# Eight-core layer kernel: weight loads in parts among the copies of v, split first loads, norms fused into the shifted rows, cap as a two-element scan

## Chip, cores, metric

One Trainium2 chip; the program runs on all 8 cores, one batch element each, and the cores exchange nothing. Times are device microseconds of the slowest core. Engines: PE = TensorE, DVE = VectorE, ACT = ScalarE, POOL = GpSimd, SP = SyncE, which here only issues DMAs.

## What is computed

x has shape (8, 256, 128), in fp32. `F` is a stack of six layers of local attention and feed-forward, `M` is a memory that is updated once for each of 256 rows.

```python
x = x + 0.5 * F(layernorm(x))
x = x + M(layernorm(x))
x = x + 0.5 * F(layernorm(x))

def F(x):                                   # six layers
    for i in range(6):
        x = attn(shift(x), Wqkv[i], q_scale[i], k_scale[i], Wo[i]) + x
        x = ffn(shift(x), ...) + x          # LayerNorm, W1, gelu gate, W2
    # shift: the upper 64 channels move down by one row
    # attn: 16 heads of 64, l2-normed q and k, rotary, windows of 32 with one look back

def M(x):                                   # k: 64 features, v: 128
    k, v, q = phi(Wk xn), Wv xn, phi(Wq xn)             # xn = rmsnorm(x), phi = elu + 1
    for t in range(256):
        surprise = norm(v[t] - k[t] @ Mem)
        Mem = ln(Mem + eta * surprise * outer(k[t], v[t]))  # over all 64 x 128
    return x + Wout (q @ Mem)
```

## The kernel before

**Layout.** Channels lie on the 128 partitions, the 256 rows along the free dimension. Everything is written out by hand for each engine, with semaphores; the order of the code is the order of each engine's queue. There is no planner.

**Stacks and slots.** `F` runs twice ("stacks"). A layer is cut into two halves of 128 rows, so a stack has 12 streams. The engines walk through slots: in a slot the stream `p` is projected (q, k, v in six fills of 512 columns, L910, then rotated on DVE, L1278 and L1282, summed on POOL, L1445, transposed, L925), the stream `a = p - 1` attends (scores L948, exponentials L1145, product with v L978, output L997, norm), and the stream `f = a - 1` runs its feed-forward part. A slot lasts about 19.9 us.

**v and its copies.** ACT writes the projected v into `v_rows` (L1109). SP copies it, 32 rows by 32 rows, into the windows of `v` (`place_values`, L848): 16 DMAs for the first half of a layer, 14 for the second, in two groups that wait for the two fills of v. The product with v in the next slot (L978) waits for all of them. SP also loads the weights, in the same queue and in program order: `load_projection` (scales, L824, and all of wqkv, 1.5 MB, L826), and `load_ffn` (wo, w1, two parts of w2, small; L832 to L836). In the slots with `j == 1` `load_ffn` follows the 16 copies, and the next slot begins with `load_projection`, so some 2.6 MB are issued in one go. wqkv, wo, w1 and w2 are double buffered by layer.

**First loads.** x (128 KB), then all constants (706 KB: rotary tables, identity, mean and centring matrices, biases, masks), then everything of layers 0 and 1. Each engine's first instruction waits for the constants.

**layer_norm** at the entry of a stack: PE means (L887), DVE subtracts (L1247), ACT squares (L1096), PE means again, ACT takes Ln and Exp (L1098, L1100), DVE multiplies (L1250), and `shift` copies halves of 64 channels into `xs` (L1259, L1260). `keep_clock` (L312) runs spare bf16 multiplications of 256 columns: in the second stack 6 before the second mean and 18 behind it, before the first projection.

**The scan** (`M`) runs between the stacks. The surprise and the norm are solved as scalars that all 128 partitions hold, 256 steps one after the other. A step is, with its lines:

- DVE L561: scan of 10 elements into `res`, the results of step t
- ACT L666: `root` = Sqrt of one result. Meanwhile DVE L533 updates the rows still to come (`fac`), out of a table of products that PE makes in pieces (L611)
- DVE L533: `cap` = min(2p * root, x), one element per partition, a scalar_tensor_tensor with the root as a per-partition scalar
- ACT L673: `w_rows` = Sqrt(x - cap), 20 elements. Meanwhile DVE L522: `carry`, four products into PSUM behind the coefficients that PE summed (L645), and L529: scan of 40 elements (`poly`)
- POOL L758: the terms of the step after the next, which PE sums over the partitions (L645, 128x40, fp32)

The lines L533 and L91 are those of helpers. Every 16 steps ("chunk") the memory is folded: `turn_weights` (L623), `e_scaled` (L541), `change_memory` (L628), `m`; pieces for the next chunk run at steps 10, 12 and 14, and two more at 0 and 8. After the last step a chain of single instructions leads over PE, ACT (`mem_T`, L788) and PE (L784) to `mid_end_dve`: x plus the answer (L794), plus `skip` (L796), and a copy of it to `skip` (L798). Then the second stack begins.

## Time and profile before

| | us |
|---|---|
| three runs | 854.47, 855.6 (median), 870.6 |
| the profiled execution | 855.39 |
| its span on the slowest core (6) | 853.6 |
| spans of cores 0 to 7 | 851.6, 847.8, 848.5, 844.9, 853.2, 848.1, 853.6, 846.3 |
| first to last instruction of stack 1, scan part, stack 2 (core 6) | 0 to 272, 272 to 586, 586 to 853 |

Busy shares of the span on core 6: PE 86%, PE weight loads 60%, DVE 72%, ACT 60%, POOL 40%. A line of a timeline gives the start and the duration in microseconds from the span's start, the engine, the line, the operation, output and inputs, and in brackets how long the engine had been idle and whose event ended it; "issue" is idle time in which it waited for nothing that the profile shows. Equal instructions in a row are merged (x16). SPq is SP issuing a DMA.

### The profile page before, as it was taken

Reading aid. Unit: us, or ns where it says so; the run is one execution under the profiler, and the core shown is the slowest. Engines: PE = TensorE matmul, PEld = TensorE weight load, DVE = VectorE, ACT = ScalarE, POOL = GpSimd, SP = SyncE. Lnnn points to the kernel's source line nnn. Section 1 sums busy time; section 2 is a strip of 40 time slices with the busy share of each in tenths; the row PEclk is TensorE's granted clock in tenths of the full one; section 3 lists DMA queues with packets and bytes.
Section 4 is the critical chain, followed back from the end, with each engine's and each line's share of the span. In section 5 each row is a group of like instructions: output and inputs, shape, how many; then the busy total and the mean of one; then the engine's idle time right before and its main releaser. Section 6 shows DMA issues by size and latency. Waiting matters only on the chain.

```text
span 853.6 us, 24349 instructions; the slowest of 8 cores (844.9 to 853.6 us)
## 1 busy us (share of the span) xinstructions
PE 731.0 (86%) x9129; PEld 516.3 (60%) x9129; DVE 610.9 (72%) x2140; ACT 514.9 (60%) x1244; POOL 341.8 (40%) x613
## 2 busy tenths in 40 slices
PE   4798998898999688888888888878798998889987
PEld 1366666666667466666666666654466666566666
...
DMA packets 41854, 59.94 MB, mean 70 GB/s; under 512 B 8588, under 2 KB 27016, under 8 KB 40200
## 3 DMA queue, kind: packets, MB, share of 16 engines
...
HBM read 34.26 MB, written 0.13 MB: 40 GB/s over the span
## 4 chain that ended last, share of the span: by engine, by line
DVE 33%; PE 29%; ACT 17%; issue 15%; POOL 4%; DMA 1%; DVEq 0%; SPq 0%; ACTq 0%; POOLq 0%
DVE prod L1282 6%; DVE poly L529 6%; PE bank_m L997 5%; PE bank_p L910 5%; PE bank_o L645 4%; PE bank_p L925 4%; DVE res L561 4%; DVE cap L533 4%; DVE prod L1278 4%; ACT L1228 3%; ACT root L666 3%; DVE bank_o L522 2%; PE bank_m L1008 2%; PE bank_t L961 2%; ACT prob L1145 2%
## 5 line engine op out<-in xcount | busy, mean ns | idle before, releaser
L645 PE MATMUL bank_o<-terms,ones 128*128 128x40 f32 x512 | 165.5, 425 | 38.3 <-POOL terms L758 30.2
L645 PEld LDWEIGHTS bank_o<-terms,ones 128*128 128x128 f32 x512 | 128.2, 311 | 89.8 <-POOL terms L758 67.0
L910 PE MATMUL bank_p<-wqkv,xs 128*128 128x512 f32 x288 | 153.4, 646 | 7.3 <-DVE prod L1282 3.8
L1445 POOL TENSOR_TENSOR turned<-prod 128x512 f32<-128x512 f32 x96 | 120.1, 1272 | 57.8 <-DVE prod L1282 57.8
L758 POOL TENSOR_TENSOR terms<-fac 128x20 f32<-128x20 f32 x254 | 56.1, 221 | 182.1 <-DVE fac L533 181.0
L673 ACT ACTIVATE w_rows<-cap,res 128x20 f32<-128x20 f32 x256 | 80.0, 312 | 76.6 <-DVE cap L533 75.3
L1439 POOL TENSOR_TENSOR diff<-diff,rnorm 128x512 f32<-128x512 f32 x48 | 50.1, 1043 | 131.9 <-DVE diff L1310 131.9
L666 ACT ACTIVATE root<-res 128x1 f32<-128x1 f32 x256 | 51.9, 203 | 76.4 <-DVE res L561 76.4
L1278 DVE TENSOR_TENSOR prod<-bank_p,rots 128x512 f32<-128x512 f32 x96 | 65.9, 686 | 40.3 <-ACT sq L1117 40.3
L910 PEld LDWEIGHTS bank_p<-wqkv,xs 128*128 128x128 f32 x288 | 49.9, 199 | 61.0 <-DVE prod L1282 27.3
L1451 POOL TENSOR_TENSOR turned<-turned,rnorm 128x512 f32<-128x512 f32 x48 | 50.1, 1043 | 86.4 <-ACT rnorm L1125 83.0
L1117 ACT ACTIVATE sq<-bank_p 128x512 f32<-128x512 f32 x96 | 56.8, 592 | 33.9 <-PE bank_p L910 32.8
L533 DVE SCALAR_TENSOR_TENSOR cap<-res,root 128x1 f32<-128x1 f32 x255 | 55.8, 219 | 19.1 <-ACT root L666 0.3
L925 PE MATMUL bank_p<-const,turned 128*128 128x128 f32 x384 | 55.6, 277 | 15.3 <-DVE prod L1282 10.6
L529 DVE TENSOR_TENSOR_SCAN poly<-w_rows,bank_o 128x40 f32<-128x40 f32 x256 | 60.4, 236 | 8.8
L1282 DVE TENSOR_TENSOR prod<-bank_p,rots 128x512 f32<-128x512 f32 x96 | 65.3, 680 | 0.0
L1290 DVE TENSOR_REDUCE ssq<-sq 128x8 f32<-128x512 f32 x96 | 61.8, 666 | 0.0
L978 PEld LDWEIGHTS bank_o<-v,probT 64*32 64x32 f32 x3072 | 33.9, 105 | 41.1 <-issue 39.1
L925 PEld LDWEIGHTS bank_p<-const,turned 128*128 128x128 f32 x384 | 42.9, 141 | 23.3 <-DVE prod L1282 17.4
L561 DVE TENSOR_TENSOR_SCAN res<-w_rows,poly 128x10 f32<-128x10 f32 x256 | 45.6, 178 | 8.9
L522 DVE TENSOR_TENSOR bank_o<-res,carry 128x4 f32<-128x4 f32 x256 | 41.8, 163 | 8.3 <-PE bank_o L645 7.4
L978 PE MATMUL bank_o<-v,probT 64*32 64x65 f32 x3072 | 42.4, 225 | 5.5 <-issue 4.1
...
## 6 DMA issues: line engine op xcount, KB each, us to landing
v<-v_rows SPq DMA_DIRECT2D x360, 65.0 KB, 2.0
...
const<-in_consts SPq DMA_DIRECT2D x1, 706.0 KB, 6.4
...
```

The costliest lines, as they stand in the source:

```text
L529: dve.tensor_tensor_scan(g.poly[:, t % 2, :], w_row, bank_o[t % 2][:, 0:ROW], 0.0, ALU.mult, ALU.add).then_inc(scan_ready, 1)
L533: return dve.scalar_tensor_tensor(out=out, in0=in0, scalar=scalar, in1=in1, op0=op0, op1=op1)
L561: dve.tensor_tensor_scan(now, w_row[:, 0:RESULTS], g.poly[:, t % 2, SLOTS - 1:ROW:SLOTS], 0.0, ALU.mult, ALU.add).then_inc(scanned, 1)
L645: pe.matmul(bank_o[t % 2][:, 0:ROW], g.ones[:, :], g.terms[:, t, :], start=True, stop=True).then_inc(coef_full, 1)
L666: act.activation(g.root[:, t % 4:t % 4 + 1], now[:, TAU_AT:TAU_AT + 1], ACT.Sqrt).then_inc(root_done, 1)
L673: act.activation(g.w_rows[:, t % (2 * STEPS), :].rearrange("p (a b) -> p a b", b=SLOTS)[:, :, 1:3], g.cap[:, 0:1].unsqueeze(2).to_broadcas ...
L910: pe.matmul(bank_p[i % 2][:, :], xs[:, HALF * j:HALF * j + HALF], wqkv[:, p, at:at + GROUP], start=True, stop=True).then_inc(proj_full, 1)
L925: last = pe.transpose(bank_p[n % 2][:, 128 * c:128 * c + 128], turned[:, n, 128 * c:128 * c + 128], ident)
L978: last = pe.matmul(bank_o[e][32 * g:32 * g + 32, VALUES * c:VALUES * (c + 1)], probT[rows, u, 128 * c + 32 * g:128 * c + 32 * g + 32], v[r ...
L1278: dve.tensor_tensor(prod[:, n % 2, 0, :].rearrange("p (h d) -> p h d", d=HEAD_DIM), bank, c_table, ALU.mult).then_inc(prod_done, 1)
L1282: dve.tensor_tensor(prod[:, n % 2, 1, :].rearrange("p (h r d) -> p h r d", h=GROUP_HEADS, r=2), swapped, s_table, ALU.mult)\
L1445: pool.tensor_tensor(turned[:, n, :], prod[:, n % 2, 0, :], prod[:, n % 2, 1, :], ALU.add).then_inc(turned_done, 1)
```

## The change

- **Weights in parts.** wqkv is loaded as three parts of 0.5 MB (q, k, v) with a semaphore pair each, and wo apart from the FFN's weights. In a slot with `j == 0`: wo of the next layer, the first copies of v, the v part of the next layer, the second copies. With `j == 1`: scales and q part of the layer after the next, the first copies, the FFN's weights of the next layer, the second copies, the k part.
- **First loads.** x, the small constant matrices (199 KB), the q part of layer 0, rotary tables, scales, k part, v part, masks; then the first copies of v among the rest. ACT loads its table before it waits for the constants. The masks are cast behind the first slot's projections. PE runs 6 and 12 spare multiplications of 128 columns in the first norm.
- **Norms.** One product with the centring matrix gives the centred rows in PSUM; ACT squares them from there, and the shifted rows are written straight from PSUM times the deviation. DVE's subtraction, its multiplication and the copies go. The answer of `M` is added to `skip`, into which POOL added x before; one of the two additions and the copy go.
- **Cap.** The root is written into the `res` row, beside a constant one, and `cap` is a scan of two elements: (1 * 3e38) min root, then (2p * root) min x.
- **Clock.** 8 and 2 spare multiplications around the last `turn_weights`.

Core of the diff (context and semaphore declarations left out):

```diff
...
-        U_AT, TAU_AT, X_AT, TWICE_P = 2, 3, 7, 9
+        ONE_AT, ROOT_AT, RESULT_AT = 0, 1, 2
+        U_AT, TAU_AT, X_AT, TWICE_P = RESULT_AT + 2, RESULT_AT + 3, RESULT_AT + 7, RESULT_AT + 9
+        HUGE = 3e38
...
-                vv=sb("vv", [128, SEQ]), poly=sb("poly", [128, 2, ROW]), res=sb("res", [128, 4, RESULTS]),
-                root=sb("root", [128, 4]), cap=sb("cap", [128, 1]), wc=sb("wc", [128, 2, STEPS]),
+                vv=sb("vv", [128, SEQ]), poly=sb("poly", [128, 2, ROW]), res=sb("res", [128, 4, RESULT_AT + RESULTS]),
+                cap=sb("cap", [128, 2]), wc=sb("wc", [128, 2, STEPS]),
...
-                dve.tensor_tensor_scan(now, w_row[:, 0:RESULTS], g.poly[:, t % 2, SLOTS - 1:ROW:SLOTS], 0.0, ALU.mult, ALU.add).then_inc(scanned, 1)
+                dve.tensor_tensor_scan(now[:, RESULT_AT:], w_row[:, 0:RESULTS], g.poly[:, t % 2, SLOTS - 1:ROW:SLOTS], 0.0, ALU.mult, ALU.add).then_inc(scanned, 1)
...
-                    dve.reciprocal(g.f[:, c % 2:c % 2 + 1], g.root[:, (t - 1) % 4:(t - 1) % 4 + 1]).then_inc(f_done, 1)
+                    dve.reciprocal(g.f[:, c % 2:c % 2 + 1], g.res[:, (t - 1) % 4, ROOT_AT:ROOT_AT + 1]).then_inc(f_done, 1)
-                stt(g.cap[:, :], now[:, TWICE_P:TWICE_P + 1], g.root[:, t % 4:t % 4 + 1], now[:, X_AT:X_AT + 1], ALU.mult, ALU.min).then_inc(capped, 1)
+                dve.tensor_tensor_scan(g.cap[:, :], now[:, ONE_AT:TWICE_P + 1:TWICE_P - ONE_AT], now[:, ROOT_AT:X_AT + 1:X_AT - ROOT_AT], HUGE,
+                                       ALU.mult, ALU.min).then_inc(capped, 1)
-            dve.reciprocal(g.f[:, (NCH - 1) % 2:(NCH - 1) % 2 + 1], g.root[:, SEQ % 4:SEQ % 4 + 1]).then_inc(f_done, 1)
+            dve.reciprocal(g.f[:, (NCH - 1) % 2:(NCH - 1) % 2 + 1], g.res[:, SEQ % 4, ROOT_AT:ROOT_AT + 1]).then_inc(f_done, 1)
...
             turn_weights, change_memory, _ = fold(NCH)
+            keep_clock(pe, 8, SPARE_STACK)
             turn_weights()
+            keep_clock(pe, 2, SPARE_STACK)
             change_memory()
...
-                    act.activation(g.root[:, t % 4:t % 4 + 1], now[:, TAU_AT:TAU_AT + 1], ACT.Sqrt).then_inc(root_done, 1)
+                    act.activation(now[:, ROOT_AT:ROOT_AT + 1], now[:, TAU_AT:TAU_AT + 1], ACT.Sqrt).then_inc(root_done, 1)
...
-                               g.cap[:, 0:1].unsqueeze(2).to_broadcast([128, RESULTS, 2]), ACT.Sqrt, bias=now[:, X_AT:X_AT + 1], scale=-1.0)\
+                               g.cap[:, 1:2].unsqueeze(2).to_broadcast([128, RESULTS, 2]), ACT.Sqrt, bias=now[:, X_AT:X_AT + 1], scale=-1.0)\
...
-            pool.wait_ge(cleared, CLEARS - 1)
+            pool.wait_ge(cleared, CLEARS - 2)
+            pool.memset(g.res[:, :, ONE_AT], 1.0).then_inc(cleared, 1)
+            pool.wait_ge(md_dve, MD_DVE["x"])
+            pool.tensor_tensor(skip[:, :], skip[:, :], x[:, :], ALU.add).then_inc(skip_added, 1)
...
             dve.wait_ge(fin_pe, 2)
-            dve.tensor_tensor(x[:, :], x[:, :], bank_s[1][:, 0:SEQ], ALU.add).then_inc(fin_dve, 1)
-            dve.wait_ge(fin_dve, 1)
-            dve.tensor_tensor(x[:, :], x[:, :], skip[:, :], ALU.add).then_inc(fin_dve, 1)
-            dve.wait_ge(fin_dve, 2)
-            dve.tensor_copy(skip[:, :], x[:, :]).then_inc(fin_dve, 1)
+            dve.wait_ge(skip_added, 1)
+            dve.tensor_tensor(skip[:, :], skip[:, :], bank_s[1][:, 0:SEQ], ALU.add).then_inc(fin_dve, 1)
...
-            sp.dma_start(const[:, :], consts).then_inc(const_in, 16)
-            def load_projection(layer):
-                p = layer % 2
+            sp.dma_start(const[:, IDENT0:MASK0], consts[:, IDENT0:MASK0]).then_inc(const_in, 16)
+            def load_scales(layer):
-                sp.dma_start(scale_in[:, p, :, :], scales[layer % LAYERS]).then_inc(scale_at[p], 16)
+                sp.dma_start(scale_in[:, layer % 2, :, :], scales[layer % LAYERS]).then_inc(scale_at[layer % 2], 16)
+            def load_part(layer, kind, landed):
-                sp.dma_start(wqkv[:, p, :], w_qkv[layer % LAYERS]).then_inc(wqkv_in[p], 16)
+                cols = slice(INNER * "qkv".index(kind), INNER * "qkv".index(kind) + INNER)
+                sp.dma_start(wqkv[:, layer % 2, cols], w_qkv[layer % LAYERS, :, cols]).then_inc(landed[layer % 2], 16)
+            def load_wo(layer):
+                wait(sp, f_full, count(4, HALVES * (layer - 2) + 1, 0))
+                sp.dma_start(wo[:, layer % 2, :, :], w_o[layer % LAYERS].rearrange("(c p) n -> p c n", p=128)).then_inc(wo_in[layer % 2], 16)
-                sp.dma_start(wo[:, p, :, :], w_o[layer % LAYERS].rearrange("(c p) n -> p c n", p=128)).then_inc(wo_in[p], 16)
...
-            load_projection(0)
+            load_part(0, "q", q_in)
+            sp.dma_start(const[:, ROT0:IDENT0], consts[:, ROT0:IDENT0]).then_inc(rot_in, 16)
+            load_scales(0)
+            load_part(0, "k", k_in)
+            load_part(0, "v", val_in)
+            sp.dma_start(const[:, MASK0:], consts[:, MASK0:]).then_inc(mask_in, 16)
+            sp.wait_ge(setup, 6)
+            place_values(0, 0)
+            load_wo(0)
+            load_part(1, "q", q_in)
+            load_scales(1)
+            place_values(0, 1)
-            load_projection(1)
-            load_ffn(1)
-            sp.dma_start(skip[:, :], xT).then_inc(x_in, 16)
-            sp.dma_start(memw[:, :], mem_w).then_inc(memw_in, 16)
-            sp.wait_ge(setup, 7)
+            load_part(1, "k", k_in)
+            load_part(1, "v", val_in)
+            load_wo(1)
-                    if attend is not None:
-                        layer, _, j = place(attend)
-                        if j == 0 and layer >= 1 and layer + 1 < stacks * LAYERS:
-                            load_projection(layer + 1)
-                    if project is not None:
-                        for e in range(2):
-                            place_values(project, e)
-                    if attend is not None:
-                        if j == 1 and layer >= 1 and layer + 1 < stacks * LAYERS:
-                            load_ffn(layer + 1)
+                    layer, _, j = place(attend) if attend is not None else (stacks * LAYERS, 0, 0)
+                    if j == 0 and 1 <= layer < stacks * LAYERS - 1:
+                        load_wo(layer + 1)
+                    if j == 1 and layer + 2 < stacks * LAYERS:
+                        load_scales(layer + 2)
+                        load_part(layer + 2, "q", q_in)
+                    if project:
+                        place_values(project, 0)
+                    if j == 0 and 1 <= layer < stacks * LAYERS - 1:
+                        load_part(layer + 1, "v", val_in)
+                    if j == 1 and layer + 1 < stacks * LAYERS:
+                        load_ffn(layer + 1)
+                    if project:
+                        place_values(project, 1)
+                    if j == 1 and layer + 2 < stacks * LAYERS:
+                        load_part(layer + 2, "k", k_in)
+                    if attend == 0:
+                        sp.dma_start(skip[:, :], xT).then_inc(x_in, 16)
+                        sp.dma_start(memw[:, :], mem_w).then_inc(memw_in, 16)
...
                 else:
-                    pe.wait_ge(fin_dve, 2)
-                for step in range(2):
-                    if step:
-                        keep_clock(pe, 6 if stack else 0, SPARE_MID)
-                        pe.wait_ge(pro_act, 3 * stack + 1)
-                    pe.matmul(bank_m[:, SEQ * step:SEQ * step + SEQ], mean_w, (pro[:, 0, :] if step else x[:, :]),
-                              start=True, stop=True).then_inc(pro_pe, 1)
+                    pe.wait_ge(fin_dve, 1)
+                pe.matmul(bank_m[:, 0:SEQ], center_w, (skip if stack else x)[:, :], start=True, stop=True).then_inc(pro_pe, 1)
+                if stack:
+                    keep_clock(pe, 6, SPARE_MID)
+                else:
+                    pe.wait_ge(setup, 1)
+                    warm_up(pe, 6)
+                pe.wait_ge(pro_act, 3 * stack + 1)
+                pe.matmul(bank_m[:, SEQ:2 * SEQ], mean_w, pro[:, 0, :], start=True, stop=True).then_inc(pro_pe, 1)
+                if stack == 0:
+                    warm_up(pe, 12)
...
-                    if j == 0:
-                        pe.wait_ge(wqkv_in[p], 16 * (layer // 2 + 1))
+                if j == 0 and u == 0:
+                    pe.wait_ge({"q": q_in, "k": k_in, "v": val_in}[kind][p], 16 * (layer // 2 + 1))
...
+                if s == 0 and u == 0:
+                    pe.wait_ge(mask_cast, 1)
...
-                    pe.wait_ge(setup, 7)
+                    pe.wait_ge(setup, 6)
...
+            act.preload_act_table_set("natural_log_exp_and_others")
-            act.preload_act_table_set("natural_log_exp_and_others")
-                act.wait_ge(pro_dve, 2 * stack + 1)
-                act.activation(pro[:, 0, :], x[:, :], ACT.Square).then_inc(pro_act, 1)
+                act.wait_ge(pro_pe, 2 * stack + 1)
+                act.activation(pro[:, 0, :], bank_m[:, 0:SEQ], ACT.Square).then_inc(pro_act, 1)
...
-            dve.tensor_copy(mask[:, :, :], const[:, MASK0:CONST_COLS].rearrange("p (j n) -> p j n", j=HALVES)).then_inc(setup, 1)
-            dve.wait_ge(setup, 7)
-            def layer_norm(stack):
-                dve.wait_ge(pro_pe, 2 * stack + 1)
-                dve.tensor_tensor(x[:, :], x[:, :], bank_m[:, 0:SEQ], ALU.subtract).then_inc(pro_dve, 1)
-                dve.wait_ge(pro_act, 3 * stack + 3)
-                dve.wait_ge(pro_dve, 2 * stack + 1)
-                dve.tensor_tensor(x[:, :], x[:, :], pro[:, 2, :], ALU.mult).then_inc(pro_dve, 1)
-                dve.wait_ge(pro_dve, 2 * stack + 2)
+            dve.wait_ge(setup, 6)
+            def cast_masks():
+                dve.wait_ge(mask_in, 16)
+                dve.tensor_copy(mask[:, :, :], const[:, MASK0:CONST_COLS].rearrange("p (j n) -> p j n", j=HALVES)).then_inc(mask_cast, 1)
...
-                dve.tensor_copy(xs[0:64, t:t + HALF], x[0:64, t:t + HALF]).then_inc(xs_done, 1)
-                dve.tensor_copy(xs[64:128, t + 1:t + HALF + 1], x[64:128, t:t + HALF]).then_inc(xs_done, 1)
+                dve.wait_ge(pro_act, 3 * (s // STREAMS) + 3)
+                dve.tensor_tensor(xs[0:64, t:t + HALF], bank_m[0:64, t:t + HALF], pro[0:64, 2, t:t + HALF], ALU.mult).then_inc(xs_done, 1)
+                dve.tensor_tensor(xs[64:128, t + 1:t + HALF + 1], bank_m[64:128, t:t + HALF], pro[64:128, 2, t:t + HALF], ALU.mult).then_inc(xs_done, 1)
...
+                        if p == 0:
+                            cast_masks()
...
```

## Rows read from the trace of the kernel before

**Rows 1.** Timeline from 0 us: start us, us, engine line op, count [idle before <-releaser].

```profile
3.08 3.31 SPq L833 DMA_DIRECT2D w<-in_w  x1
...
7.72 1.19 PE L887 MATMUL bank_m<-x,const 128*128 128x256 f32 x2 [7.72 <-DMA const<-in_consts]
...
9.62 0.42 DVE L1247 TENSOR_TENSOR x<-x,bank_m 128x256 f32<-128x256 f32 x1
...
12.76 0.42 DVE L1250 TENSOR_TENSOR x<-x,pro 128x256 f32<-128x256 f32 x1 [2.72 <-ACT pro L1100]
...
13.90 3.75 PE L910 MATMUL bank_p<-wqkv,xs 128*128 128x512 f32 x4 [2.14 <-DMA wqkv<-in_w_qkv]
```

**Rows 2.** DMA issues: tile, queue, count, KB each, median us to landing.

```profile
v<-v_rows SPq DMA_DIRECT2D x360, 65.0 KB, 2.0
...
const<-in_consts SPq DMA_DIRECT2D x1, 706.0 KB, 6.4
```

**Rows 3.** Windows: length, busy us per engine, granted clock, DMA share, GB/s.

```profile
312.00:580.00 268.00, 230.08 (x720) 170.56 (x720) 221.58 (x1254) 124.50 (x479) 77.01 (x341) 0.50 0.00 1
586.00:590.00 4.00, 2.85 (x12) 1.23 (x9) 1.91 (x4) 1.19 (x2) 0.55 (x1) 1.00 0.00 0
```

**Rows 4.** Timeline of two steps of the scan.

```profile
460.16 0.94 PE L611 MATMUL bank_p<-v,va_rows 32*128 32x174 f32 x2
...
460.39 0.22 DVE L533 SCALAR_TENSOR_TENSOR cap<-res,root 128x1 f32<-128x1 f32 x1
460.52 0.16 DVE L522 TENSOR_TENSOR bank_o<-res,carry 128x4 f32<-128x4 f32 x1
...
460.64 0.31 ACT L673 ACTIVATE w_rows<-cap,res 128x20 f32<-128x20 f32 x1 [0.29 <-DVE cap L533]
...
460.99 0.18 DVE L561 TENSOR_TENSOR_SCAN res<-w_rows,poly 128x10 f32<-128x10 f32 x1
...
461.09 0.25 DVE L533 SCALAR_TENSOR_TENSOR fac<-bank_s,w_rows,fac 128x40 f32<-128x40 f32 x1
...
461.72 0.17 DVE L522 TENSOR_TENSOR bank_o<-res,carry 128x4 f32<-128x4 f32 x1
```

**Rows 5.** Timeline of DVE, carry's wait at a chunk's border: first and last of 15.

```profile
310.27 0.17 DVE L522 TENSOR_TENSOR bank_o<-res,carry 128x4 f32<-128x4 f32 x1 [0.28 <-PE bank_o L645]
...
556.36 0.17 DVE L522 TENSOR_TENSOR bank_o<-res,carry 128x4 f32<-128x4 f32 x1 [0.24 <-PE bank_o L645]
```

**Rows 6.** Timeline from the end of the scan part to the second stack's first projection.

```profile
578.89 0.42 DVE L794 TENSOR_TENSOR x<-x,bank_s 128x256 f32<-128x256 f32 x1 [3.26 <-PE bank_s L784]
...
579.83 1.22 PE L887 MATMUL bank_m<-x,const 128*128 128x256 f32 x2 [0.97 <-DVE x L796]
...
583.02 3.53 PE L312 MATMUL bank_o<-mask,identb 128*128 128x256 bf16 x18
...
586.39 1.02 PE L910 MATMUL bank_p<-wqkv,xs 128*128 128x512 f32 x2
```

**Rows 7.** Source L978, idle before it, us and times: core 3, then core 4.

```profile
  issue: 35.2, 48
...
  issue: 50.7, 59
```

**Rows 8.** Timeline of PE, one group of L978 on core 6.

```profile
732.78 0.69 PE L978 MATMUL bank_o<-v,probT 64*32 64x65 f32 x44
735.37 0.42 PE L978 MATMUL bank_o<-v,probT 64*32 64x65 f32 x20 [1.89 <-issue]
```

**Rows 9.** Timeline of SP's queue in one slot.

```profile
715.91 10.74 SPq L848 DMA_DIRECT2D v<-v_rows  x16
...
727.32 0.61 SPq L833 DMA_DIRECT2D w<-in_w  x1
...
729.61 0.36 SPq L836 DMA_DIRECT2D small<-in_smalls  x1
```

**Rows 10.** The page, part 5: busy us, mean ns of one | idle before.

```profile
L529 DVE TENSOR_TENSOR_SCAN poly<-w_rows,bank_o 128x40 f32<-128x40 f32 x256 | 60.4, 236 | 8.8
```

15 lines of the change are left out of this document (9 added, 6 removed).

## The prediction

> **What bounds the kernel now.** The profiled slowest core spans 853.6 us, and its execution took 855.39 us, so 1.8 us lie outside the span; the median of the runs is 855.6, so a sum made against this execution stands for the median too. I read the views in the order start, scan, second entry, steady slots, because each has another limit. A share over the whole says little.
>
> *Start.* The first multiplication needs x and all constants, and begins at 7.72; the first projection begins at 13.90 [rows 1]. The constants are 706 KB and land 6.4 us after their issue [rows 2]. Look at 9.62: DVE's subtraction starts 0.7 us after the multiplication ended, because DVE was still behind its own setup.
>
> *Scan.* From 312 to 580 us nothing moves over DMA, and TensorE is granted 0.50, its 1.2 GHz level [rows 3]. One step is a ring over DVE and ACT. In an ordinary one cap starts at 460.39; carry (L522) at 460.52; ACT's w_rows runs from 460.64 for 0.31; the result scan starts at 460.99 [rows 4]. Two branches hang on cap and meet in that scan: cap 0.22, handoff 0.03, w_rows 0.31, handoff 0.04, which is 0.60; and cap's 0.13 on DVE, then carry and the polynomial, 0.47 more, which is also 0.60. They are even, so a gain needs both. The second thing to see is TensorE: a piece of the update table (L611) starts at 460.16, the coefficients queue behind it, and carry waits to 461.72. Carry waits alike in every chunk: the first such row shown is at 310.27 and the last at 556.36, with 14 chunks of 17.58 between them, always 0.24 to 0.28 [rows 5]. In a chunk 16 x 1.055 would be 16.9; the other 0.7 is such waits and added DVE work.
>
> *Second entry.* After the scan: DVE adds twice (578.89), then TensorE centres (579.83), squares, means, and runs 18 spare multiplications from 583.02 for 3.53 us, 0.20 each; only then comes the projection at 586.39 [rows 6]. The granted clock is 0.50 until about there and 1.00 from 586 [rows 3].
>
> *Slots.* A stream slot takes 19.9 us and is paced by TensorE, ACT and DVE in turn. What differs between cores is this: on core 3 (844.9 us) the v multiplications (L978) were preceded by "issue" idle 48 times, once per group, 35.2 us; on core 4 (853.2 us) 59 times, 50.7 us [rows 7]. The extra ones fall inside a group, where no semaphore is waited for. Core 6 shows one: 44 of 64 done, 1.89 idle, then the other 20 at 735.37 [rows 8], after the loads of layer weights had been issued, from 727.32 to 729.97 those of the FFN [rows 9] and behind them the 1.5 MB of wqkv.
>
> **The change, part by part.**
>
> *Split first loads.* The first multiplication now needs x and 199 KB instead of 706. The copies of v land 2.0 us after their issue, the old load of constants 6.4 [rows 2], which from 7.6 back puts its issue at 1.2. So the new one lands between 3.2 and 7.6; by size in between, 1.2 + 2.0 + 0.28 x 4.4, it is 4.5. From 7.72 to 13.90 are 6.18 [rows 1]. Of these go: 0.67, since the square reads PSUM and no longer waits for DVE's setup (9.62 against 8.91 + 0.04); 0.45 for the subtraction; and from 12.76 on, a product of 0.42 and two copies of 64x128, 0.94 with handoffs, give way to two half products. A product of 64x128 with PSUM is between such a copy (0.22) and the 128x256 product (0.42); at 0.30 each the first half is ready 0.3 earlier, and the 0.2 that L910 then still waited for wqkv goes. 6.18 - 1.6 = 4.6, so the projection starts at 9.1 instead of 13.9: 4.8. The q part must be there: x, these constants and q are 839 KB, and 834 KB were there at 7.6 before. k and v follow: x, constants, scales and wqkv, 2.5 MB, were there when the wait before 13.90 ended, and x to v with tables is 2.25 MB, wanted four us after the first projection, by 13.2: just in time. The 6 and 12 small warming multiplications lie in waits. They and the shorter gaps should bring the clock up sooner: four half projections took 3.75 at 13.90 and two took 1.02 at 586.39 [rows 1, 6], 0.94 against 0.51 each. If half of the first two projections' 1.7 is won: 0.8. **Start: 5.6**, bounds 3.0 and 7.5.
>
> *Cap as a scan of two.* The instruction with a per-partition scalar takes 0.22, 255 times; a scan of 40 takes 236 ns [rows 10], one of 10 takes 180 [rows 4]: 1.9 ns per element, so a scan of two about 165. The ACT branch gains 0.055. On DVE's branch carry started 0.13 after cap; after the ten-element scan the next instruction starts 0.10 later (460.99 to 461.09), so a gain of 0.03 to 0.055. Both branches together: 0.045 a step (bounds 0, if 0.13 is carry's own, and 0.06). In the first half of a chunk all steps get it: 7 x 0.045 = 0.32. In the half with pieces TensorE sets the pace: from 460.16 to 461.72 is piece 0.87, coefficients 0.65 and 0.04, for nearly two steps of DVE; the shorter steps only lengthen carry's wait there. Between such waits TensorE leaves about 0.12 a chunk to be gained. So 0.44 in each of 14 chunks, 0.7 in the last, which has no new pieces, 0.4 in the first: **scan 7.3**, bounds 0 and 14. (255 x 0.055 = 14 is what the edit would bring with TensorE free.)
>
> *Leaving the scan.* Eight spare multiplications before turn_weights take 1.6, at 0.20 each [rows 6]; they lie beside carry, polynomial, result scan, root, reciprocal and a GpSimd product, six instructions of about 0.2 with their handoffs, 1.5 at the least. Two more take 0.4 beside e_scaled. I let 0.07 stick out. The skip addition goes to GpSimd, which waits for the table of products afterwards; uncovered it would cost under a microsecond, once. One of the two DVE additions goes: 0.46. The subtraction gives 0.46 too, but six spare multiplications stand before the mean product, so at 0.50 it is hidden, and so are the fused products behind the eighteen. All hangs on the clock. TensorE would now work from the last coefficients to L784 with hardly a gap, which before it did only from 579.83 on, and the level rose by 586. If it rises before L887: centring 0.7, square 0.46, then the mean's start, 0.45 and 18 x 0.11 = 2.4 to the projection, 3.6 instead of 6.56. With 0.46 and 0.1 from L784, less 0.07: **3.4**; if not, 0.4.
>
> *Norms into the shifted rows.* Counted in the two places above; elsewhere nothing. The mask cast goes behind DVE's last clamp of the first slot, where DVE idles until the first scores; uncovered it would cost one product's length, 0.4.
>
> *Weights in parts.* SP issues in order. In a slot it makes 16 issues of v copies from 715.91 on, 10.74 us, to 726.65, and needs 2.0 to land, while the multiplications that read them start at 732.8: 4.1 of cover [rows 9, 8]. The four FFN loads now stand between the two halves of these copies: 727.32 to 729.97 is 2.65, so 1.5 are left and no slot is lengthened. What waits behind them is the second half's copies, and behind those TensorE. The parts of k, q, wo and scales stand where SP idles. The gain is in the gaps: the slowest core has 8.7 us more than core 3, all of it at such times. 1.5 MB in 12 KB rows becomes three loads of 0.5 MB in 4 KB rows at three moments. I take half: **4.3**, bounds 0 and 8.7. The Trainium skill (Runtime: NRT & Kernel Launch, Instruction fetch mechanics) has instruction fetch hidden behind issue; by it the gaps would not hang on the weights, and this term would be 0, a rival below. The trace leaves room for doubt of that rule, as core 3 has none. The page DMA: Bandwidth & Descriptors (Queues, rings and completion order) has each engine take turns between queues by whole packets of several descriptors; by it a third of the row's length would mean a third of the gap, a gain of 5.8 in place of 4.3, if fetching is the cause.
>
> Sum: 5.6 + 7.3 + 3.4 + 4.3 = 20.6; 853.6 - 20.6 + 1.8 = **834.8 us**.
>
> **Rivals.**
> *TensorE and carry keep the scan, and the clock rises late.* Then the scan gives 1.5 and the second entry 0.4: 20.6 - 5.8 - 3.0 = 11.8, **843.6**. For it: TensorE is 86% busy in the scan, at half clock [rows 3]. Against: half of a chunk has no piece.
> *The gaps stay.* Parts are in flight during more of the slot, and a gap needs only one moment; this gives 834.8 + 4.3 = **839.1**. For it: the total of bytes is unchanged. Against: rows of 12 KB are in flight at the gap shown.
> *The v copies come late* (the other side). At the start the issue at L833, behind 1.5 MB and wo, took SP 3.31 us [rows 1]; two such in place of 0.61 and 0.43 would make the four FFN issues 5.6 longer, 4.1 more than the cover. Attention then waits 4.1 in each of the ten slots that load an FFN: 834.8 + 41 = **876**. It decides from 3.7 us of added issue time, where the 2.2 beyond the cover take back 22 us. For it: one queue, in order. Against: issues behind wo took 0.6 and 0.4 here [rows 9], and no 1.5 MB lies ahead of them any more.
>
> **Chances.** Forecast 0.58 (own range 829 to 840), scan and clock 0.20, gaps 0.14, late copies 0.05, and 0.03 for more than forecast (scan 12, gaps gone, about 826). The range that leaves out 2 in 10 is 827 to 845. A measurement here tells about 2%, 17 us, from no change: faster means under 838.5. That is most of the forecast (0.50), the 0.03, and the better edge of the others (0.10): 0.63; same 0.33; slower 0.04.
>
> **What would show it.** First L910 near 9, with its wait not for a DMA; cap near 165 ns, carry about 0.10 after it, chunks of 17.1, longer waits of carry for TensorE at L611's steps; from last result scan to L910 about 10 instead of 13.6, with 1.00 granted before 580; L978's "issue" count near 50 on all cores. Wrong if chunks stay at 17.58, if L978 shows waits for the v copies, or if the first projection waits for a weight part.

## The result and the profile after

The changed kernel takes 844.5 us (median of 843.26, 845.34, 844.38 and 844.63) against 855.0 for the kernel before beside it: ratio 0.9889, 95% interval 0.9855 to 0.9923. That is 1.1% faster, inside the 2% that a measurement here can tell, and 9.7 us above the 834.8 forecast, outside the forecast's own 829 to 840. In some executions the cores of one die are granted a lower clock and take a few per cent longer, and ratios are taken without them. The profiled execution took 843.26 us. Its spans by core:

```profile
core 0: 840.1 us, clock 0.816
...
core 4: 841.4 us, clock 0.817
...
die 0 (median of its cores): 838.7 us, clock 0.817
die 1 (median of its cores): 838.5 us, clock 0.817
```

The slowest core went from 853.6 to 841.4, a gain of 12.2. By stage, each number the median over the eight cores of the time between two named instructions of the profiled execution:

| stage | before | after | gain | forecast |
|---|---|---|---|---|
| span's start to first projection | 13.95 | 9.49 | 4.5 | 4.8 |
| to the first result of the FFN (fq) | 34.52 | 35.06 | -0.5 | 0.8 |
| to the last one of stack 1 | 218.08 | 217.34 | 0.7 | part of the gaps' 4.3 |
| to the first result of the scan | 26.85 | 26.98 | -0.1 | 0 |
| scan, first to last result | 280.52 | 277.47 | 3.1 | 7.3 |
| last result to first projection of stack 2 | 12.89 | 12.61 | 0.3 | 3.4 |
| to the first fq of stack 2 | 34.27 | 34.17 | 0.1 | 0 |
| to its last | 217.58 | 216.33 | 1.3 | part of the gaps' 4.3 |

By the terms of the forecast: start 3.9 of 5.6, scan 3.05 of 7.3, leaving the scan 0.25 of 3.4 (0.28 and 0.10, less 0.13 ahead of the scan). What is left of the slowest core's 12.2 is 5.0, against the 4.3 of the gaps. It is a remainder and no measurement of the gaps: it sets a slowest core against medians of cores, and in the table's two slot stages (to the last fq of each stack) the medians gained 2.0 together. So two terms are missing for the most part, one is short, and one is met in the slowest core.

The start, in the timeline of core 4 (columns as in [rows 1]):

```profile
5.18 1.19 PE L919 MATMUL bank_m<-x,const 128*128 128x256 f32 x2 [5.18 <-DMA const<-in_consts]
...
7.92 1.49 PE L315 MATMUL bank_o<-identb 128*128 128x128 bf16 x12
9.91 3.75 PE L950 MATMUL bank_p<-wqkv,xs 128*128 128x512 f32 x4 [0.50 <-issue]
```

The first multiplication begins at 5.18 instead of 7.72 [rows 1] and the projection at 9.91 instead of 13.90, waiting for no DMA. On this core the four half projections still take 3.75.

The scan. First the page's rows of its instructions, then two ordinary steps on core 4, which answer to [rows 4]:

```profile
L772 POOL TENSOR_TENSOR terms<-fac 128x20 f32<-128x20 f32 x254 | 56.6, 223 | 178.5 <-DVE fac L541 177.3
...
L537 DVE TENSOR_TENSOR_SCAN poly<-w_rows,bank_o 128x40 f32<-128x40 f32 x256 | 60.4, 236 | 8.8
...
L596 DVE TENSOR_TENSOR_SCAN cap<-res 128x2 f32<-128x2 f32 x255 | 50.4, 197 | 18.9 <-ACT res L677 0.3
```

```profile
455.64 0.22 POOL L772 TENSOR_TENSOR terms<-fac 128x20 f32<-128x20 f32 x1 [0.83 <-DVE fac L541]
455.66 0.22 DVE L596 TENSOR_TENSOR_SCAN cap<-res 128x2 f32<-128x2 f32 x1
455.80 0.15 DVE L530 TENSOR_TENSOR bank_o<-res,carry 128x4 f32<-128x4 f32 x1
...
455.91 0.31 ACT L684 ACTIVATE w_rows<-cap,res 128x20 f32<-128x20 f32 x1 [0.29 <-DVE cap L596]
455.99 0.24 DVE L537 TENSOR_TENSOR_SCAN poly<-w_rows,bank_o 128x40 f32<-128x40 f32 x1
...
456.26 0.18 DVE L569 TENSOR_TENSOR_SCAN res<-w_rows,poly 128x10 f32<-128x10 f32 x1
```

The scan of two still takes 0.22 here, no less than the instruction it replaced [rows 4]. Look at the line above it: GpSimd's product of terms starts 0.02 earlier and ends 0.02 before cap does. In ten of a chunk's sixteen steps the product starts 8 to 31 ns ahead of cap, and cap ends 13 to 18 ns after it (medians by step). At the border between two chunks, where the product starts only 163 ns after cap, cap takes 152 ns. And in the first step behind a border, and in about half of the second ones, the product is only 5 ns ahead, and it is the product that becomes longer:

```profile
433.03 0.25 POOL L772 TENSOR_TENSOR terms<-fac 128x20 f32<-128x20 f32 x1 [0.42 <-DVE fac L541]
433.03 0.16 DVE L596 TENSOR_TENSOR_SCAN cap<-res 128x2 f32<-128x2 f32 x1
433.11 0.19 DVE L530 TENSOR_TENSOR bank_o<-res,carry 128x4 f32<-128x4 f32 x1
433.23 0.31 ACT L684 ACTIVATE w_rows<-cap,res 128x20 f32<-128x20 f32 x1 [0.23 <-DVE cap L596]
```

0.16 for cap, 0.25 for the product, carry 0.08 after cap instead of 0.14: this is the step that the forecast had counted for all. Over the eight cores the border between the two cases is sharp. Where the product was 7 to 44 ns ahead, cap was held up in all of 1259 steps and ended 11 to 20 ns after it; where it was 1 to 5 ns ahead, cap took about 162 ns in 170 of 171 steps, and the product about 253 instead of 219. The Trainium skill (SBUF — State Buffer, Who interferes with whom) says that a DVE instruction with two inputs from SBUF contends with a GpSimd instruction that reads SBUF, and that the order of issue decides which of the two is blocked. The trace agrees. The same section calls what they share an exclusive lock. The trace shows less than two instructions one after the other: behind the product's end cap needs 16 ns and not its own 160, and the product loses 34 ns to cap and not 160.

Leaving the scan, PE on core 4 from the spare multiplications on (the part before answers to [rows 6]):

```profile
567.61 1.91 PE L320 MATMUL bank_p<-mask,identb 128*128 128x256 bf16 x8
...
573.59 1.15 PE L798 MATMUL bank_s<-mem_T,memw 128*128 128x256 f32 x2
575.25 1.22 PE L919 MATMUL bank_m<-skip,const 128*128 128x256 f32 x2 [0.51 <-DVE skip L809]
...
578.40 3.17 PE L320 MATMUL bank_o<-mask,identb 128*128 128x256 bf16 x18
581.40 1.88 PE L950 MATMUL bank_p<-wqkv,xs 128*128 128x512 f32 x4
```

TensorE works from 567.6 on, but idles 0.51 at 574.7, while DVE adds to skip. The granted clock rose 12.0 us after the last result on this core and 11.5 after it in the median, as before (11.6).

The gaps. Idle ahead of the v multiplications that waits for nothing, on core 4, before 50.7 us in 59 [rows 7]:

```profile
L1020 PEld LDWEIGHTS bank_o<-v,probT x3072: 102/106/110, 34.9 to 826.2; 64*32 64x32 f32 x192
...
its engine sat idle before it (us, times) until:
  issue: 34.6, 46
  ACT probT L1198: 3.2, 4
```

This core now has 34.6 us in 46 stretches; over the cores it is 34.4 to 37.6 in 46 to 50, where before it was 34.9 to 50.7 in 47 to 59. No wait for the copies of v is in the list.

### The profile page after: what moved, and what is told of

Read it like the earlier page. It is cut to its first block, busy times and chain, and to the rows that moved or that the text cites. A ratio compares the mean times of both kernels' runs of the same rounds, so it can differ in the third digit from the quotient of the medians.

```text
span 841.4 us, 24452 instructions; the slowest of 8 cores (836.5 to 841.4 us)
## 1 busy us (share of the span) xinstructions
PE 732.9 (87%) x9157; PEld 518.4 (62%) x9157; DVE 605.0 (72%) x2134; ACT 514.7 (61%) x1244; POOL 342.8 (41%) x615
## 4 chain that ended last, share of the span: by engine, by line
DVE 34%; PE 28%; ACT 17%; issue 16%; POOL 4%; DMA 0%; DVEq 0%; ACTq 0%; SPq 0%; POOLq 0%
DVE prod L1321 6%; DVE poly L537 6%; PE bank_m L1039 5%; PE bank_o L654 4%; PE bank_p L965 4%; DVE res L569 4%; DVE prod L1317 4%; PE bank_p L950 3%; DVE cap L596 3%; ACT L1270 3%; ACT res L677 3%; DVE bank_o L530 3%; PE bank_m L1050 2%; DVE o L1363 2%; DVE ssq L1329 2%
## 5 line engine op out<-in xcount | busy, mean ns | idle before, releaser
L950 PE MATMUL bank_p<-wqkv,xs 128*128 128x512 f32 x288 | 150.4, 633 | 5.9 <-DVE prod L1321 4.5
L677 ACT ACTIVATE res<-res 128x1 f32<-128x1 f32 x256 | 51.9, 203 | 78.6 <-DVE res L569 78.6
L1317 DVE TENSOR_TENSOR prod<-bank_p,rots 128x512 f32<-128x512 f32 x96 | 65.9, 686 | 34.2 <-ACT sq L1159 34.2
L950 PEld LDWEIGHTS bank_p<-wqkv,xs 128*128 128x128 f32 x288 | 48.1, 194 | 57.8 <-DVE prod L1321 24.7
L596 DVE TENSOR_TENSOR_SCAN cap<-res 128x2 f32<-128x2 f32 x255 | 50.4, 197 | 18.9 <-ACT res L677 0.3
L1020 PEld LDWEIGHTS bank_o<-v,probT 64*32 64x32 f32 x3072 | 33.5, 105 | 36.5 <-issue 34.6
L1039 PE MATMUL bank_m<-oT,wo 128*128 128x128 f32 x384 | 47.0, 275 | 0.0
```

The lines of the kernel that those rows point to most:

```text
L677: act.activation(now[:, ROOT_AT:ROOT_AT + 1], now[:, TAU_AT:TAU_AT + 1], ACT.Sqrt).then_inc(root_done, 1)
L950: pe.matmul(bank_p[i % 2][:, :], xs[:, HALF * j:HALF * j + HALF], wqkv[:, p, at:at + GROUP], start=True, stop=True).then_inc(proj_full, 1)
L1039: last = pe.matmul(bank_m[:, 0:HALF], wo[:, p, c, :], oT[:, s % 2, c, :], start=(c == 0), stop=(c == PAIRS - 1))
L1317: dve.tensor_tensor(prod[:, n % 2, 0, :].rearrange("p (h d) -> p h d", d=HEAD_DIM), bank, c_table, ALU.mult).then_inc(prod_done, 1)
```

## The experiments

Theory 1: GpSimd's product, started just ahead of cap, holds cap up and hides the faster instruction. Rivals: TensorE's coefficients set the pace of the scan (theory 2), or cap's 0.2 is its own time after a wait (theory 3). Beside them stand the clock's late rise, the gaps and the start. Thirteen kernels ran. Each stage time is again a median of eight cores of one profiled execution; a chunk is the median distance of result scans 16 steps apart. The ratios of slot_filled and best have intervals that touch the 2% from which a measurement here tells a change.

| run | us (ratio to before, 95%) | scan | a chunk |
|---|---|---|---|
| changed kernel | 844.5 (0.9889) | 277.5 | 17.39 |
| cap_old | 846.0 (0.990, 0.988 to 0.992) | 280.5 | 17.58 |
| product_late | 864.4 (1.012, 1.010 to 1.013) | 299.3 | 18.65 |
| cap_scalars | 859.3 (1.005, 1.003 to 1.007) | 291.5 | 18.1 |
| product_root | 848.8 (0.993, 0.991 to 0.995) | 281.0 | 17.63 |
| product_nudged | 841.8 (0.985, 0.982 to 0.988) | 277.5 | 17.4 |
| product_odd | 836.2 to 878.7 | 273.4 | 17.13 |
| old_cap_odd | 848.1, one execution | 285.5 | 17.88 |
| gap_filled | 840.9 (0.985, 0.983 to 0.986) | 277.6 | 17.4 |
| filled_no_ten | 839.7, one execution | 277.6 | 17.4 |
| slot_filled | 839.4 (0.984, 0.979 to 0.988) | 277.5 | 17.4 |
| whole_wqkv | 846.7 (0.991, 0.988 to 0.994) | 277.6 | 17.4 |
| no_warm_up | 844.0, one execution | 277.6 | 17.4 |
| best | 835.6 (0.977, 0.973 to 0.982) | 273.4 | 17.13 |

**Size of the edit: cap_old.**

```diff
-                dve.tensor_tensor_scan(g.cap[:, :], now[:, ONE_AT:TWICE_P + 1:TWICE_P - ONE_AT], ...
+                stt(g.cap[:, 1:2], now[:, TWICE_P:TWICE_P + 1], now[:, ROOT_AT:ROOT_AT + 1], now[:, X_AT:X_AT + 1], ALU.mult, ALU.min)
```

> The changed kernel with the old cap instruction (a product with a per-partition scalar, then min); all else stays. In the changed kernel the two-element cap took 152 ns in the one step of a chunk in which GpSimd has no product (o = 15) and 145 to 174 in four others, but 205 to 228 in the rest, where it ends 16 to 18 ns after GpSimd's product of terms (L772). Theory 1 (GpSimd's product holds cap up): the old form's own time is 204 to 210, so it is back at 204 to 230 and the scan, first to last result, goes from 277.5 to 280.5: the change was worth 3 us of scan and 0.3 to 0.4% of the time. Theory 2 (TensorE's coefficients set the pace of the scan): the same 3 us or less, so this run gives the size of the edit by itself and does not part the theories. The total stays within 3 us of 848.

Scan 280.5, cap at 202 to 229 in all steps, each step as in the kernel before. The edit is worth 3.05 us and everything that the scan gained comes from it. The total is only 1.5 above the changed kernel's; in this profile the clock also rose 1.3 us sooner after the scan, without any edit there.

**Product behind cap: product_late.**

```diff
                 pool.wait_ge(bulk_done, t)
+                pool.wait_ge(capped, t)
```

> The changed kernel; GpSimd's product of terms (L772) waits for cap of the same step as well, so it starts about 0.2 us later and beside no cap. Theory 1 (the product, started 17 ns before cap, holds cap up until it ends): cap takes about 150 ns in every step, an ordinary step falls from 1.045 to about 0.99, the scan from 277.5 to about 270. Theory 2 (TensorE sets the pace): cap takes 150 but carry then waits for the coefficients, which start 0.2 later: chunks stay at 17.4 or grow to 17.8. Theory 3 (cap's 205 to 228 are its own time after a wait): cap stays at 205 to 228 and the scan at 277.5 or above.

Source view of cap's line, core 4 (duration least/median/most):

```profile
L596 DVE TENSOR_TENSOR_SCAN cap<-res x255: 143/161/164, 287.0 to 585.4; 128x2 f32<-128x2 f32 x128
```

Cap is at 161 to 163 in 13 steps of a chunk and at 144 to 154 in the other three, so theory 3 falls; in the changed kernel the same line reads 143/207/230. And the ring of DVE and ACT by itself takes 0.997 in the steps in which nothing is late, 0.05 less than 1.05: the size that the forecast had. But seven steps of a chunk now take 1.19 to 1.50, because TensorE's coefficients are late, and the scan grew by 22 us. The 270 of the expectation was wrong: theory 2 holds as well, behind theory 1. TensorE has no room for a product that comes 0.3 later.

**Product behind the root: product_root.** The same edit with `root_done` for `capped`.

> The changed kernel; GpSimd's product of terms waits for the root of its step instead of for cap. GpSimd starts about 80 ns after what it waits for and DVE about 34, so the product should start some 45 ns behind cap instead of 17 ahead of it. Theory 1 (whoever starts first keeps the other out): cap takes about 160 ns in every step, the product 250 or so, and it ends about 0.1 us later than now, less than half of the delay of the run with the product behind cap (which took the ordinary even step to 0.997 but the odd ones to 1.19 to 1.32, waiting for TensorE). TensorE's coefficients come 0.1 later where it has slack of 0.3, so chunks fall from 17.4 to about 16.8 and the scan from 277.5 to about 268. Theory 2 (TensorE has no slack for even that): scan 277 or more, with cap at 160 and longer waits of carry.

Two steps on core 4, POOL and DVE:

```profile
438.82 0.16 DVE L596 TENSOR_TENSOR_SCAN cap<-res 128x2 f32<-128x2 f32 x1
438.90 0.16 DVE L530 TENSOR_TENSOR bank_o<-res,carry 128x4 f32<-128x4 f32 x1
438.93 0.22 POOL L773 TENSOR_TENSOR terms<-fac 128x20 f32<-128x20 f32 x1 [0.78 <-ACT res L677]
...
439.81 0.16 DVE L596 TENSOR_TENSOR_SCAN cap<-res 128x2 f32<-128x2 f32 x1
439.92 0.22 POOL L773 TENSOR_TENSOR terms<-fac 128x20 f32<-128x20 f32 x1 [0.41 <-ACT res L677]
...
440.21 0.17 DVE L530 TENSOR_TENSOR bank_o<-res,carry 128x4 f32<-128x4 f32 x1 [0.24 <-PE bank_o L654]
```

The product starts 0.11 behind cap, not 0.045. In the first step cap, carry and polynomial run freely and it takes 0.99; in the second carry waits to 0.40 after cap for the coefficients. Carry's waits for them grew from 8.4 us in 17 rows to 18.1 in 63, and the chunk to 17.63. The waits show a pattern: in the program's order a piece of the update table (L620) stands behind the coefficients of every other step, and if those are late the piece is, and the coefficients behind the piece.

**Only in odd steps: product_odd.** On top of the filled gaps below.

```diff
                 pool.wait_ge(bulk_done, t)
+                if t % 2:
+                    pool.wait_ge(root_done, t)
```

> The kernel with the filled slots; GpSimd's product of terms waits for the root in the odd steps only. With it in all steps, cap was free of the product (160 ns) and ten ordinary steps of a chunk took 1.00, but TensorE's coefficients came late in five (waits of carry of 0.18 to 0.40), and the chunk grew from 17.42 to 17.62. A piece of the update table follows the coefficients of an even step; those come from the product of an even step, so late even products push the piece and the coefficients behind it. Theory 1 with TensorE as the second bound: odd steps without a wait fall to 1.00, even ones keep their early product, carry's waits stay at 0.17 to 0.26; chunk 17.1 to 17.3, scan 273 to 276, total 1.5 to 4 below the 839.4 of the kernel with filled slots. Theory 2 (any delay of the product lengthens the chunk): scan 277.5 or more.

Scan 273.4 on all eight cores, chunk 17.13: the ordinary odd steps 1.00, and the coefficients ahead of a piece are as early as they were. The four executions of this kernel took 836.2 to 878.7, so only the scan is read from it, and the run called best, below, gives the total.

**The same order with the old cap: old_cap_odd.**

> The same order of GpSimd's product (behind the root in odd steps) and the filled slots, but with the old cap instruction, whose own time was 202 to 211. Theory 1: the odd steps lose 0.015 each against the 219 to 230 of before, the scan falls from 280.5 only to about 279, and the two-element cap is worth 5 to 6 us there instead of 3: the product hides part of its gain, as a wait does. If the order of the product is worth 4 us with either form, theory 1 is wrong and the gain came from something else in the order, such as TensorE's coefficients.

The scan did not fall to 279, it rose to 285.5: the odd steps took 1.11. A timeline of one on core 4:

```profile
441.46 0.22 DVE L541 SCALAR_TENSOR_TENSOR cap<-res 128x1 f32<-128x1 f32 x1
441.57 0.22 POOL L774 TENSOR_TENSOR terms<-fac 128x20 f32<-128x20 f32 x1 [1.00 <-ACT res L677]
441.60 0.22 DVE L530 TENSOR_TENSOR bank_o<-res,carry 128x4 f32<-128x4 f32 x1
...
441.85 0.24 DVE L537 TENSOR_TENSOR_SCAN poly<-w_rows,bank_o 128x40 f32<-128x40 f32 x1
```

Cap takes 219 ns with no product ahead of it, so that is its own time after a wait, and not 0.205 as I had read it. And carry, which also reads two tensors from SBUF, starts 28 ns behind the product: it takes 219 instead of 166 and ends 27 ns after the product. With the new cap carry starts 0.08 after it, 30 ns ahead of the product, and runs freely. So the same product, moved by the same time, costs 0.05 a step behind the slow cap and gains 0.05 behind the fast one. My figure for the scan missed, by an own time that I had wrong and by carry, which I had left out. What it shows supports theory 1: what decides is who starts first, for carry as for cap. The square of cap forms and orders reads 280.5 and 285.5 with the old form, 277.5 and 273.4 with the new; with the product moved the new form is worth 12 us.

**One tensor input: cap_scalars.**

```diff
-                dve.tensor_tensor_scan(g.cap[:, :], ...
+                dve.tensor_scalar(g.cap[:, 1:2], now[:, TWICE_P:TWICE_P + 1], now[:, ROOT_AT:ROOT_AT + 1], now[:, X_AT:X_AT + 1], ALU.mult, ALU.min)
```

> The changed kernel with cap as one instruction with a single tensor input and two per-partition scalars, the root and x. Theory 1 (two tensor inputs from SBUF are what meets GpSimd's product): cap's time no longer depends on GpSimd and its spread over the steps of a chunk is under 10 ns; if its own time is about 150, the scan falls to about 270, if about 210 it stays at 277 to 280. Theory 3 (its own time after a wait): the spread over the steps stays at 60 ns or more.

```profile
L596 DVE TENSOR_SCALAR cap<-res x255: 256/272/275, 294.1 to 584.5; 128x1 f32<-128x1 f32 x128
```

271 to 274 in 13 of the 16 steps, 256 to 266 in the other three, whether a product runs beside it or not. The spread of 18 is over the 10 that I gave; the three faster steps are those in which other work keeps DVE busy until cap. Theory 3 would have wanted 60. For theory 1 the run decides less than I had expected of it: cap now ends at least 60 ns after the product beside it in any case, so a hold until 16 ns after the product would not show in it. Whether a form with one tensor input escapes the hold stays open; that two inputs from SBUF are what matters is the rule cited above, and no run here varies it alone. The form as such costs 0.11 more than the scan of two, so it is no way out.

**One wait more: product_nudged.** In every step `pool.wait_ge(scanned, t)` behind the first wait.

> The kernel with the filled slots; in every step GpSimd's product waits for one more semaphore that has long been set (the result scan of the same step), which costs GpSimd one instruction of some 50 ns and so moves the product from 17 to 30 ns ahead of cap to some 20 to 40 behind it. Theory 1: cap has the port first and takes 160 in every step, and the product ends 0.05 to 0.1 later than in the changed kernel instead of 0.13: chunk 17.2 to 17.5. If cap stays at 205 to 228 with the product behind it, theory 1 is wrong.

Inconclusive on theory 1: the product started 2 to 31 ns ahead of cap, as without the edit, and the scan stayed at 277.5. A wait on a semaphore that is already set moved GpSimd's start by nothing that can be seen.

**The clock's rise: gap_filled.**

```diff
                 else:
+                    keep_clock(pe, 3, SPARE_MID)
                     pe.wait_ge(fin_dve, 1)
```

> The changed kernel with three more spare multiplications after the last multiplication by the output weights (L798), while DVE adds to skip: the only gap of about 0.5 us that TensorE has between the last coefficients of the scan and the projection. In the changed kernel the granted clock rose 9.8 to 12.6 us after the last result (median 11.5) and the projection began 12.6 after it (median of the cores). Theory A (the gap at L798 is what kept the rise late): the rise comes 2 to 4 us earlier and the projection at 10 to 11. Theory B (the rise does not hang on that gap): rise and projection stay within 0.4 of 11.5 and 12.6. The total moves by less than 3 us either way, so the stage is read, not the total.

```profile
573.72 1.15 PE L798 MATMUL bank_s<-mem_T,memw 128*128 128x256 f32 x2
574.66 0.85 PE L320 MATMUL bank_o<-mask,identb 128*128 128x256 bf16 x3
575.38 1.22 PE L920 MATMUL bank_m<-skip,const 128*128 128x256 f32 x2
...
578.36 2.13 PE L320 MATMUL bank_o<-mask,identb 128*128 128x256 bf16 x18
580.33 1.91 PE L951 MATMUL bank_p<-wqkv,xs 128*128 128x512 f32 x4
```

Theory A: the rise comes 8.7 us after the last result instead of 11.5, the projection 11.2 after it instead of 12.6, and the first fq of stack 2 33.05 after that instead of 34.2. The eighteen take 2.13 instead of 3.17. The eight profiles with the gap have the rise at 10.1 to 12.2 in the median of their cores, the seven without it at 8.4 to 9.4, so it is no chance of one execution. The size is less sure: two of the eight with the gap, cap_old and no_warm_up, have the projection at 12.0 and 33.05 after it, so against them the filled gap gains 0.7 to 0.8 in the first stage and nothing in the second. The projection came a little later than the expected 10 to 11.

**Without the ten: filled_no_ten.** L664 and L666 taken out.

> The kernel with the gap at L798 filled, but without the eight and two spare multiplications (L664, L666) that the change added behind the scan. With them and the filled gap the clock rose 8.8 us after the last result and the projection began 11.2 after it (medians of 8 cores). Theory A (the rise follows from when TensorE's work becomes gapless, and with the ten that is 567 us, at the last coefficients): without them it becomes gapless only at 571 to 572, rise 10 to 11.5, projection near 12.5. Theory B (these ten do nothing, the gap alone mattered): within 0.3 of 8.8 and 11.2.

Rise 8.4, projection 11.05: theory B. The ten spare multiplications of the change did nothing but stick out by 0.09: the centring product comes 6.59 after the last result without them and 6.68 with them, before the change 7.05. What it lacked was three in another place.

**The first slots: slot_filled.** Gaps of 0.6 to 2.05 us in the first slot of each stack, and two at the start of the second, get 4 to 14 spare multiplications of 256 columns each (in the first stack twice as many of 128).

```diff
+                    fill(0, 9 if stack else 4)
                     if p is not None:
                         project(p, 2)
...
+                        fill(0, 4)
                         transpose_qk(p, 2)
+                    fill(0, 14)
```

> The kernel with three more spare multiplications after L798, and in the first slot of each stack (projections only) and at the start of the second slot spare multiplications where TensorE idles 0.6 to 1.75 us. With the gaps the granted clock fell back to 0.50 for 3.4 to 10.3 us on every core within 20 us of the projection in both stacks. Theory A (these gaps bring the fall): no fall there on most cores, and from the first projection to the first result of the FFN, 34.9 and 33.1 us, 1 to 2 us less in each stack: total 837 to 839. Theory B (the fall comes whatever TensorE does there): clock rows as before, total 841 or above.

First the changed kernel's windows on core 0, in which the clock falls twice after it had risen at 9.4; then the same stretch with the slots filled, on core 2 (columns as in [rows 3]):

```profile
14.00:23.00 9.00, 5.04 (x20) 2.27 (x19) 5.84 (x12) 5.01 (x11) 6.20 (x6) 1.00 0.39 93
23.00:26.50 3.50, 2.96 (x70) 1.82 (x70) 0.50 (x1) 0.60 (x1) 0.00 (x0) 0.51 0.88 231
...
29.90:33.30 3.40, 3.40 (x21) 0.88 (x27) 1.13 (x2) 1.77 (x4) 1.04 (x1) 0.50 0.68 190
```

```profile
14.00:24.00 10.00, 8.92 (x75) 5.54 (x73) 7.13 (x13) 5.05 (x12) 6.89 (x6) 1.00 0.39 95
24.00:34.00 10.00, 7.16 (x178) 5.05 (x178) 3.70 (x6) 3.39 (x6) 2.28 (x3) 1.00 0.83 186
```

With TensorE at work for 8.92 of 10 us instead of 5.04 of 9 the clock stays up, in the first stack on seven cores of eight, in the second on all. The time won is small. In stack 2 it is 33.05 to 32.97. In stack 1 it is 35.06 to 34.37, but the eight profiles that have the same start with unfilled slots read 34.37 to 35.15, and the five with filled slots 34.12 to 34.86, so it can hardly be told from the scatter. The higher clock gained little there; what the slots waited for instead was not taken apart. The total, 839.4, overlaps with the 840.9 of gap_filled.

**Small multiplications at the start: no_warm_up.** The six and the twelve at L315 taken out.

> The changed kernel without the six and twelve small warming multiplications at the start. Theory A (they bring the clock up early and that gives time): the clock rises 4 to 8 us later than the 8 to 14 us of the changed kernel, and from the first projection to the first result of the FFN it takes 35.5 to 36 instead of 35.0. Theory B (the time to the first result hangs on DVE, ACT and the falls of the clock at 23 to 34 us): the same 34.4 to 35.2.

Rise at 12.5 to 15.3, 35.89 to the first fq, above the 34.37 to 35.15 of the eight profiles that have them: theory A. Against the changed kernel's profile they bring 0.8 us, and that one still shows a loss of 0.5 against before, so without them the stage would be 1.4 worse: the slots behind a projection that comes 4.5 us earlier are no shorter for it. What makes those 1.4 was not taken apart.

**Weights in one load: whole_wqkv.** From the third layer on.

```diff
+                    if j == 0 and 1 <= layer < stacks * LAYERS - 1:
+                        load_scales(layer + 1)
+                        load_whole(layer + 1)      # wqkv[:, p, :] in one transfer
+                        load_wo(layer + 1)
-                        load_part(layer + 2, "q", q_in)     # and the parts of v and k
```

> The changed kernel with the weights of q, k and v of each layer from the third on loaded as one transfer of 1.5 MB in 12 KB rows at the old place, wo behind it; the first two layers stay in parts. Theory G (gaps of TensorE inside a group come while these long rows are in flight): on several of the 8 cores the gaps over 0.3 us grow from 1 to 4 us to 3 to 12 us a core again, the slowest core's slots lengthen by 3 to 6 us in sum and the total is 847 to 850. Theory H (the gaps do not hang on the form of the load): gaps and total as in the changed kernel, 843 to 846.

The same view of core 4 as above:

```profile
L1020 PEld LDWEIGHTS bank_o<-v,probT x3072: 102/106/110, 32.2 to 829.2; 64*32 64x32 f32 x192
...
its engine sat idle before it (us, times) until:
  issue: 48.3, 53
```

It is 48.3 in 53 on core 4, 43.0 on core 7 and 42.3 on core 2, and at most 38.2 elsewhere: theory G. Which cores are hit differs from one execution to the next, so the time, which the slowest core sets, rises only by 2.2 (846.7 against 844.5), less than the 3 to 6 I gave, and the intervals of the two ratios overlap; it is the gaps that part the theories. The edit changes two things at once, the length of the rows (12 KB for 4 KB) and the number of moments at which they are loaded (one for three), and which of them matters stays open.

What TensorE waits for in these gaps can be read from the DMA packets of the traces. Inside the groups of v multiplications the eight cores together have 20 idle stretches of 0.3 us or more before, 4 in the changed kernel and 11 in this one. Queue q8 brings a core 72 or 73 packets of 16 KB of instructions in the whole span, one in some 12 us. Each of the 35 stretches ended 1.0 to 1.6 us after such a packet had ended; the 1.89 at 733.48 of [rows 8] ended 1.42 after the one that ran from 732.98 to 733.96. So in these gaps TensorE most likely waited for its own instructions, which come over the DMA engines as the weights do. No run varies this by itself.

**Together: best.** product_odd without the ten spare multiplications.

> The changed kernel with what helped put together: spare multiplications after L798 and in the first slot of each stack, GpSimd's product behind the root in odd steps, and without the ten spare multiplications behind the scan. The stages so far say: scan 273.4 instead of 277.5, second entry 11.1 instead of 12.6, to the first FFN result of stack 2 33.0 instead of 34.2, first stack 0 to 1.5 less; sum 7 to 9 us below the 844.5 of the changed kernel, so 835 to 838, and a ratio to the kernel before of 0.977 to 0.982. If it is 840 or more, the gains of the scan are given back in the slots.

835.6, ratio 0.977 (0.973 to 0.982): 8.9 us below the changed kernel. Spans of 829.1 to 834.0. On the page cap now reads 178 ns in the mean instead of 197, half-way to its own 160.

```profile
L596 DVE TENSOR_TENSOR_SCAN cap<-res 128x2 f32<-128x2 f32 x255 | 45.5, 178 | 18.8 <-ACT res L675 0.3
```

In an odd step, here in the timeline of core 4, the product now follows cap and carry:

```profile
443.02 0.16 DVE L596 TENSOR_TENSOR_SCAN cap<-res 128x2 f32<-128x2 f32 x1
443.10 0.16 DVE L530 TENSOR_TENSOR bank_o<-res,carry 128x4 f32<-128x4 f32 x1
443.13 0.22 POOL L772 TENSOR_TENSOR terms<-fac 128x20 f32<-128x20 f32 x1 [0.93 <-ACT res L675]
```

## Why the prediction was wrong, by its steps

*Cap as a scan of two: wrong, and it is the largest miss.* The instruction's own time was well sized, 165 forecast and 145 to 163 measured, and so was the ring, at 0.05 a step. The step that failed is "in the first half of a chunk all steps get it". Of the seven steps meant four became shorter, by 0.02 to 0.06, and three not at all: 0.15 came instead of 0.32, and in the rest of the chunk 0.03 instead of 0.12. I had searched the ring for what follows cap and not for what runs beside it; GpSimd's product stood in the trace of before at the same place, and there it cost at most 0.01 a step, because the old cap took 219 anyway. Of the second limit, TensorE, the forecast took account, but as the only one; product_root shows how little room it leaves.

*Leaving the scan: wrong.* The failed step is "TensorE would now work from the last coefficients to L784 with hardly a gap ... if it rises before L887". I counted gaps ahead of L784 and filled them with the change's ten; the gap behind it, while DVE adds to skip, stayed at 0.51, and the rise stayed at 11.5. Even with the gap filled the rise, at 8.7, comes behind the centring product (6.68) and not before it; still the gap was worth up to 1.4 in this stage and up to 1.1 in the next, together most of the missing 3.15; against the two profiles in which the clock rose early with the gap it was worth a quarter of it. The dropped addition and what stuck out were sized right: the centring product comes 0.37 sooner, against 0.46 less 0.07.

*Start: mechanism right, too large.* The constants let the first product begin at 5.18 on core 4, not at 4.5, the half products took 0.28 and 0.30 as said, the projection came at 9.49 in the median instead of 9.1. The 0.8 from a sooner clock did not come: the rise was sooner on all cores, but the clock fell again at 23 to 25 us, as before at 27 to 35, and the stage lost 0.5.

*Weights in parts: the effect right, the size not settled, and one reading wrong.* 4.3 was forecast, "half" of 8.7 without a reason for the half; 5.0 is the remainder on the slowest core and 2.2 what whole_wqkv costs in time. All cores have 46 to 50 idle stretches, as the forecast said ("near 50"), and with one long transfer they come back. The 8.7 by which core 6 was behind core 3 were not "all of it at such times": its stretches of 0.3 us or more inside groups add up to 4.1. The case named beside the term, in which instruction fetch stays hidden and the term is 0, did not come: the 35 gaps behind instruction packets speak against it. That core 3 had none was no ground to doubt it. The rival by which the gaps stay is out, and so is the one in which the copies of v come late.

*The rival that came nearest* is the one of TensorE and a late clock: 843.6 against 844.5. Its clock half was right. Its scan half had 1.5 where 3.05 came, and named TensorE, where the first hold was GpSimd's product, and its total is near by luck: it has 1.55 too little for the scan, and 1.7 too much for the start. I gave it 0.20, too little beside 0.58 for a sum that needed both branches of an even ring, three engines and the clock to comply.
